# A graph layer on one core: order of VectorE's range arithmetic, the bias rows of the fold, and the sum of two result halves

**Profiler page.** How to read it: one execution, slowest core, us unless ns; L and a number is a source line. 1 busy time by engine, 2 the same in 40 slices (tenths; PEclk the granted TensorE clock), 3 DMA queues, 4 the chain that set the end, 5 groups by cost and what they waited for, 6 DMA issues and landing times. The chain is left out here.

```text
span 1839.5 us, 26004 instructions
## 1 busy us (share of the span) xinstructions
PE 1628.3 (89%) x8978; PEld 1348.1 (73%) x8978; DVE 1050.0 (57%) x2262; ACT 591.9 (32%) x1024; POOL 188.0 (10%) x183
## 2 busy tenths in 40 slices
PE   4488979979999799999999999999999883899993
PEld 3366734448888589888889888998898773788882
DVE  7924689985553255545544554555467765455551
ACT  3022267763332022212211221122133322455551
POOL 0800000000000044410000000000100112122121
PEclk9789989989999999999999999999999986899997
DMA  5600140004442143312011210111110217799995
GB/s 155 206 1 6 45 152 22 19 18 172 171 171 92 56 131 92 95 53 89 22 42 47 70 48 31 53 49 36 40 59 27 71 60 268 245 332 331 335 320 129
DMA packets 97811, 200.40 MB, mean 109 GB/s; under 512 B 5757, under 2 KB 8573, under 8 KB 97685
## 3 DMA queue, kind: packets, MB, share of 16 engines
q1 hardware_dynamic: 75758, 150.53, 24.4%
q0 software_dynamic: 8592, 22.45, 5.2%
q10 hardware_dynamic: 13399, 26.64, 4.2%
HBM read 148.94 MB, written 55.77 MB: 111 GB/s over the span
## 5 line engine op out<-in xcount | busy, mean ns | idle before, releaser
L602 PE MATMUL c_acc<-c_src_hot,c_dst_hot 125*128 125x313 bf16 x852 | 145.3, 306 | 21.9 <-DVE c_src_hot L544 16.6
L1608 ACT ACTIVATE a_score<-a_score,a_shift 125x1254 f32<-125x1254 f32 x40 | 53.8, 1346 | 301.2 <-DVE a_shift L1702 301.2
L602 PEld LDWEIGHTS c_acc<-c_src_hot,c_dst_hot 125*128 125x128 bf16 x852 | 69.6, 106 | 94.7 <-DVE c_src_hot L544 68.8
L2464 DVE TENSOR_TENSOR e_down_lo<-e_weights,e_down_hi 128x512 fp32r<-128x512 f32 x128 | 79.9, 687 | 81.6 <-ACT e_down_hi L2411 81.5
L2524 PEld LDWEIGHTS e_mid_bank<-e_rows_t,e_weights 128*128 128x128 f32 x1024 | 122.1, 196 | 3.7 <-ACT e_rows_t L2394 0.2
L2524 PE MATMUL e_mid_bank<-e_rows_t,e_weights 128*128 128x98 f32 x1024 | 121.7, 279 | 0.0
L544 DVE TENSOR_SCALAR c_src_hot<-g_side_no,g_col 125x625 bf16<-125x625 f16 x355 | 116.6, 381 | 0.0
L1806 PE MATMUL a_bank_c<-xnT_hi,a_query_w_hi 128*128 (+1 forms) x320 | 94.7, 296 | 8.6 <-DVE a_query_w_lo L1668 8.6
L1806 PE MATMUL a_bank_c<-xnT_lo,a_query_w_hi 128*128 (+1 forms) x320 | 92.7, 290 | 0.0
L1806 PE MATMUL a_bank_c<-xnT_hi,a_query_w_lo 128*128 (+1 forms) x320 | 92.4, 289 | 0.0
L1847 PE MATMUL a_bank_a<-a_value_hi,a_prob_t_hi 125*125 125x512 f32 x200 | 81.1, 406 | 0.0
(11 more groups left out here) (403 smaller groups left out, 4015.7 us busy)
## 6 DMA issues: line engine op xcount, KB each, us to landing
e_weights<-in_L_ffn_W SPq DMA_DIRECT2D x64, 1024.0 KB, 14.2
a_count<-counts_dram SPq DMA_DIRECT2D x40, 305.2 KB
a_hold<-hidden_dram ACTq DMA_DIRECT2D x18, 500.0 KB
hidden_dram<-a_hold ACTq DMA_DIRECT2D x15, 500.0 KB
slots_in_dram<-m_zero_rows SPq DMA_DIRECT2D x1, 6296.5 KB
e_rows<-slots_in_dram SPq DMA_DIRECT2D x32, 196.8 KB
f_query_raw<-in_L_gnn_Wq SPq DMA_DIRECT2D x4, 1024.0 KB
f_key_raw<-in_L_gnn_Wk SPq DMA_DIRECT2D x4, 1024.0 KB, 7.4
```

Source lines behind the costliest of these rows:

```text
L602: ins = pe.matmul(acc[w % 2][:, i, 0:cols.stop - cols.start], dst_hot[:, ring, :, k], src_hot[:, ring, k, cols], start=opens and k == 0, s ...
L1608: act.activation(score[t][:, :], score[t][:, :], ACT.Exp, bias=shift[:, t:t + 1], scale=SCALE).then_inc(exp_done, 1)
L2464: ins = dve.tensor_tensor(down_t[k % 2][1][:, c, :], down[k][:, c, :], down_t[k % 2][0][:, c, :].bitcast(F32), ALU.subtract)
```

**Timings so far.**

| what | us |
|---|---|
| median of 3 runs (1841.1 to 1844.3) | 1844.26 |
| the profiled execution's own time | 1841.22 |
| its span | 1839.5 |
| TensorE busy | 1628.3 (89%) |
| VectorE busy | 1050.0 (57%) |
| ScalarE busy | 591.9 (32%) |
| GpSimd busy | 188.0 (10%) |
| mean granted clock of TensorE | 0.949 |
| mix: last matmul of the first keys, of the second value row, end | 52.5, 64.9 |
| mix: VectorE idle behind the last key top | 11.98 |
| fold: last bias matmul starts, first of ten row sums stored | 576.6, 613.0 |
| `out<-acc_odd_dram`, 2500 KB, issued at 1804.3, from issue to landing | 10.2 |
| `out<-acc_dram` accumulating, 2500 KB, from issue to landing | 15.0 |
| `value_fold<-value_fold_dram`, 1024 KB into SBUF, from issue to landing | 7.1 |

**Computes.**

```python
xn = _layernorm(x)
# graph attention; x_attn has 4 x 512 columns
x_attn = agg + xn @ Wskip + bskip            # agg: attention over the edges, values xn @ Wv + bv
h = x_attn @ Wlin + blin + x_attn[:, :512]
# linear attention
k = softmax(k, axis=-2)                      # over the nodes: needs the largest key of each feature
context = einsum('bhnd,bhne->bhde', k, v)
# experts
y = segment_sum(gathered * w[:, None], token)
out = x1 + y
```

**Patch.** The call of `make_spans` moves behind the four key tops. The fold makes both bias rows of a head in one chain of matmuls with a stationary operand of two columns; the rows are gathered in two partitions, stored to DRAM in the last head and spread over 125 partitions by transfers. The last expert's rows go to the odd table; both tables are loaded into SBUF in three pieces, added by VectorE and stored.

```diff
...
         self.load_bias_row(sp, 0)
-def stage_fold(nc, inputs, folded, ident, xnT, fold_bias, row_shift, value_bias, hidden):
+def stage_fold(nc, inputs, folded, ident, xnT, fold_bias, row_shift, value_bias, bias_dram, hidden):
...
+        skip_bias = product_row[0:TOK, :]
+        bias_rows = value_bias[0:2, :, :]
+        bias_total = product_row[0:2, :]
...
             for i in range(2):
                 sp.wait_ge(stored[i], 32)
                 folded.load(sp, i, 0)
+            sp.wait_ge(head_rows_read, HEADS + 1)
+            sp.wait_ge(bias_total_ready, 1)
+            sp.dma_start(bias_dram[0:HEADS, :].unsqueeze(0), bias_rows[0:1, :, :]).then_inc(bias_stored, 16)
+            sp.dma_start(bias_dram[HEADS:HEADS + 1, :], product_row[1:2, :]).then_inc(bias_stored, 16)
+            sp.wait_ge(bias_stored, 32)
+            sp.dma_start(skip_bias, bias_dram[HEADS:HEADS + 1, :].to_broadcast([TOK, D])).then_inc(skip_bias_loaded, 16)
+            sp.dma_start(value_bias[:, :, :], bias_dram[0:HEADS, :].unsqueeze(0).to_broadcast([TOK, HEADS, D])
+                         ).then_inc(value_bias_loaded, 16)
             for t in range(NT):
                 sp.wait_ge(row_read, t + 1)
                 sp.dma_start(hidden[TOK * t:TOK * (t + 1), :], hidden_row[t % 2]).then_inc(row_stored[t % 2], 16)
             for i in range(2):
                 sp.wait_ge(row_stored[i], 16 * NT // 2)
+            sp.wait_ge(value_bias_loaded, 16)
         @block.scalar
         def _(act):
...
             dve.tensor_tensor(bias_pair[:, :, 1, :], bias_col[:, :, :], bias_pair[:, :, 0, :].bitcast(F32),
                               ALU.subtract).then_inc(pair_ready, 1)
             dve.wait_ge(pair_ready, 1)
-            dve.wait_ge(lin_bias_loaded, 16)
             dve.sem_inc(head_rows_read, 1)
             def bias_products(h, u):
...
             def head_inputs(h):
-                dve.wait_ge(head_rows_read, 2 * h + 1)
+                dve.wait_ge(head_rows_read, h + 1)
                 dve.tensor_copy(bias_now[:, :, :, :], bias_pair[:, :, :, bass.ds(h * DC, DC)].bitcast(F32)
                                 ).then_inc(now_ready, 1)
...
                     ins = dve.tensor_tensor(lin[1][:, c, :], lin_raw[:, c, :], lin[0][:, c, :].bitcast(F32), ALU.subtract)
                 ins.then_inc(lin_ready, 1)
-                dve.wait_ge(head_rows, 2 * h + 1)
-                dve.tensor_copy(value_bias[:, bass.ds(h, 1), :].rearrange("p o n -> p (o n)"), row_bank[0][0:TOK, :]
+                dve.wait_ge(head_rows, h + 1)
+                dve.tensor_copy(bias_rows[:, bass.ds(h, 1), :].rearrange("p o n -> p (o n)"), row_bank[0][0:2, :]
                                 ).then_inc(head_rows_read, 1)
-                dve.wait_ge(head_rows, 2 * h + 2)
-                dve.tensor_tensor(lin_bias[:, :], row_bank[1][0:TOK, :], lin_bias[:, :], ALU.add).then_inc(head_rows_read, 1)
+                if last:
+                    dve.wait_ge(head_rows_read, HEADS + 1)
+                    link(dve.tensor_tensor(bias_total, bias_rows[:, 0, :], bias_rows[:, 1, :], ALU.add))
+                    link(dve.tensor_tensor(bias_total, bias_total, bias_rows[:, 2, :], ALU.add))
+                    dve.tensor_tensor(bias_total, bias_total, bias_rows[:, 3, :], ALU.add).then_inc(bias_total_ready, 1)
                 if not last:
                     for u in range(DC):
                         turn_part(0, u, 16 * h + 16)
...
             link(dve.tensor_copy(shift_pair[:, :, 0, :], shift_col[:, :, :]))
             dve.tensor_tensor(shift_pair[:, :, 1, :], shift_col[:, :, :], shift_pair[:, :, 0, :].bitcast(F32),
                               ALU.subtract).then_inc(shift_pair_ready, 1)
-            dve.wait_ge(head_rows_read, 2 * HEADS + 1)
+            dve.wait_ge(lin_bias_loaded, 16)
+            dve.wait_ge(skip_bias_loaded, 16)
+            link(dve.tensor_tensor(lin_bias[:, :], skip_bias, lin_bias[:, :], ALU.add))
             for t in range(NT):
                 dve.wait_ge(rows_done, t + 1)
                 if t >= 2:
...
                 pe.wait_ge(lin_ready, h + 1)
                 pe.wait_ge(now_ready, h + 1)
-                for i in range(2):
-                    pe.wait_ge(head_rows_read, 2 * h + i)
-                    for j in range(DC):
-                        for n, (x, y) in enumerate(PARTS):
-                            ins = pe.matmul(row_bank[i][0:TOK, :], bias_now[:, i, x, j:j + 1].to_broadcast([P, TOK]),
-                                            lin[y][:, j, :], start=(j == 0 and n == 0), stop=(j == DC - 1 and n == 2))
-                    ins.then_inc(head_rows, 1)
+                pe.wait_ge(head_rows_read, h + 1)
+                for j in range(DC):
+                    for n, (x, y) in enumerate(PARTS):
+                        ins = pe.matmul(row_bank[0][0:2, :], bias_now[:, :, x, j], lin[y][:, j, :],
+                                        start=(j == 0 and n == 0), stop=(j == DC - 1 and n == 2))
+                ins.then_inc(head_rows, 1)
                 pe.wait_ge(turn_ready, 16 * h + 16)
                 if not last:
                     pe.wait_ge(raw_loaded[0], 16 * h + 32)
...
                 turn_part(0, u, 0)
             heads(pe, head)
             pe.wait_ge(shift_pair_ready, 1)
-            pe.wait_ge(head_rows_read, 2 * HEADS + 1)
+            pe.wait_ge(head_rows_read, HEADS + 1)
             for m, shift_rows_bank in enumerate((*row_bank, bias_bank)):
                 for c in range(DC):
...
                                              wt[1][0][:, f, :].bitcast(F32), ALU.mult, ALU.subtract
                                              ).then_inc(row_ready, 1)
-            edges.make_spans(dve)
             top(0)
             top(1)
             turn(0)
             top(2)
             turn(1)
             top(3)
+            edges.make_spans(dve)
             turn(2)
             turn(3)
             for u in range(TURNS, CONTEXTS):
...
+
+        def flat(dram):
+            return dram[0:N, :].rearrange("n c -> (n c)").rearrange("(p m) -> p m", p=P)
+
+        PIECE = DC * D
+        pieces = []
+        for c in range(3):
+            cols = slice(PIECE * c, min(PIECE * (c + 1), N * D // P))
+            pieces.append((cols, *(w[c][:, :, :].rearrange("p c n -> p (c n)")[:, 0:cols.stop - cols.start] for w in (up, down))))
         @block.sync
         def _(sp):
...
                     inputs.load(sp, 1, e + RING, k)
                     sp.wait_ge(tag_ready, e + 1)
                     load_rows(e + RING, k)
-            sp.wait_ge(scattered[1], 16 * (E // 2 - 1))
-            sp.dma_start(out_rows.rearrange("n c -> (n c)").rearrange("(q m) -> q m", q=16),
-                         acc_odd[0:N, :].rearrange("n c -> (n c)").rearrange("(q m) -> q m", q=16)).then_inc(copied, 16)
+            sp.wait_ge(mid_done, E)
+            sp.wait_ge(scattered[0], 16 * (E // 2))
+            for c, (cols, even, odd) in enumerate(pieces):
+                sp.dma_start(even, flat(acc_rows)[:, cols]).then_inc(even_loaded[c], 16)
+            sp.wait_ge(down_ready, E)
+            sp.wait_ge(scattered[1], 16 * (E // 2))
+            for c, (cols, even, odd) in enumerate(pieces):
+                sp.dma_start(odd, flat(acc_odd)[:, cols]).then_inc(odd_loaded[c], 16)
+            for c, (cols, even, odd) in enumerate(pieces):
+                sp.wait_ge(summed, c + 1)
+                sp.dma_start(flat(out_rows)[:, cols], even).then_inc(stored[c], 16)
+            for c in range(len(pieces)):
+                sp.wait_ge(stored[c], 16)
         @block.gpsimd
         def _(pool):
...
                         pool.wait_ge(join.acc_stored[i], 16 * ((NG + 1 - i) // 2))
                 if e >= 2:
                     pool.wait_ge(scattered[e % 2], 16 * (e // 2))
-                if e == E - 1:
-                    pool.wait_ge(scattered[0], 16 * (E // 2))
                 pool.indirect_dma_start(
-                    out=(acc_rows if e == E - 1 else (acc_rows, acc_odd)[e % 2])[:, :],
+                    out=(acc_rows, acc_odd)[e % 2][:, :],
                     out_offset=bass.IndirectOffsetOnAxis(ap=tags[:, e % RING, 1:2].bitcast(U32), axis=0),
                     in_=out[e % 2][:, :], in_offset=None, compute_op=ALU.add).then_inc(scattered[e % 2], 16)
-            pool.wait_ge(copied, 16)
-            pool.wait_ge(scattered[1], 16 * (E // 2))
-            pool.dma_start(out_rows.rearrange("n c -> (n c)").rearrange("(q m) -> q m", m=2000),
-                           acc_rows[0:N, :].rearrange("n c -> (n c)").rearrange("(q m) -> q m", m=2000),
-                           accum_op=ALU.add, max_dma_last_dim=8000).then_inc(added, 16)
-            pool.wait_ge(added, 16)
         @block.scalar
         def _(act):
...
                     expert(i, k, False)
             for k in range(RING):
                 expert(E // RING - 1, k, True)
+            for c, (cols, even, odd) in enumerate(pieces):
```

(16 more changed lines are left out.)

**Forecast.** The prediction took TensorE's 30.02 us wait behind GpSimd's hold of VectorE as the main cost. Its terms, 30 + 2 + 11 + 0 = 43 us off 1844.3, gave 1801 us, range 1792 to 1811.

**Effect.** Faster: a run takes 2.5% less time than it did.

| kernel | median us | runs | lowest to highest |
|---|---|---|---|
| before | 1844.28 | 4 | 1841.1 to 1850.37 |
| after | 1798.12 | 4 | 1796.85 to 1799.63 |

The ratio is 0.9746, with a 95% interval of 0.972 to 0.9773: 2.5% faster, 46 us by the medians. The profiled executions have spans of 1839.5 us and 1797.1 us, 42.4 us apart; the profiled execution before was 3 us faster than the median, the one after 0.8 us slower.

The account below looks back on a forecast made before the run.

Parts of the forecast that it names:

- The hold, read from one long row: Mix stage: GpSimd's tables hold VectorE's L246 for 37.74 us and TensorE stands idle behind it; moving it gives back 30 us.
- Tops and copies are not held: Mix stage: the first key top can start near 52 us, and ScalarE frees the bank near 64.5 us.
- The milder rival: Mix stage: only the copy of the turned keys is held, until 85.5 us, giving 1810 us; no separate chance given.
- Two more microseconds from the clock: Mix stage: TensorE's restart at clock 0.57, matmuls of 0.63 us against 0.40 us in the fold, gives some 2 us more.
- Fold, 11 us: Fold: half of the 24 bias matmuls a head remain, saving 2.8 us a head, 11 us in all.
- zero, give or take 3 us: Kernel end: earlier first transfer, but about 25 us to load both tables and store, landing at 1836 or 1837 us as before.

**Why the time fell by 46 us, and where the prediction was off.**

The main cause is the mix stage. Before, GpSimd wrote twenty number tables one after the other from 46.97 us on, 38.51 us long, and VectorE's one-source operation on 20x110 elements (line L246, 0.21 us of work) stood for 37.74 us until the last of them was done. The key tops stood behind it in VectorE's queue, ScalarE's exponentials behind the tops, its copies behind those, and TensorE stood idle for 30 us. Moving the spans' arithmetic behind the tops, and nothing else, took the kernel from 1842.58 to 1811.4 us. That it is the hold and not the order was shown from two sides: with the order kept and GpSimd's tables made to wait for the spans the kernel took 1810.71 us, and with order and tables kept and the two one-source operations that were held written with two sources it took 1813.73 us.

The prediction forecast 1801 us (1792 to 1811) and 1798.12 us were measured. Point by point:

- **The hold, read from one long row.** The prediction took the 37.74 us of L246 as a hold by GpSimd and the 30 us of TensorE as its price. Right, and shown as above. The Trainium skill says in "SBUF — State Buffer", section "Who interferes with whom", that GpSimd and VectorE's second pair of SBUF ports are one, that a VectorE operation in a two-port mode waits for a GpSimd instruction that holds this pair, and that an operation with two SBUF inputs contends only with a GpSimd instruction that reads SBUF. By that rule the tables, which only write, hold a one-source operation in a two-port mode and not its two-input form. The runs agree: L246 was held for 37.74 us, and L247, the next one-source operation of the spans, for 37.45 us once L246 passed; with two inputs each took 0.26 us. That L247 runs in a two-port mode is not shown by its own speed, 0.27 us with GpSimd at rest against 0.26 us with two inputs. One thing was worse than one instruction's length: a table takes 1.93 us on average, and the waiting operation found no turn between any two of the remaining ones.
- **Tops and copies are not held.** The prediction said that the first top would start near 52 us, in the midst of the tables. It started at 51.99 us. The milder rival, that the copy of the turned keys out of PSUM would be held until 85.5 us, did not happen either: it ran at 73.88 us, amid the tables, in 1.56 us for its two pieces.
- **Two more microseconds from the clock.** The prediction counted 2 us for TensorE's slow restart behind the 30 us wait, at a granted clock of 0.57. That restart went, and by the last transposes of the keys 31.5 us were gained, of 32 forecast. Then TensorE's clock fell to 0.50 between 117 and 122 us, where the same work had 1.00 before, and again to 0.66 behind 136 us: 4.4 us were given back before the end of the linear attention. The prediction left out that other stretches may turn low. But this loss is not a price of the change: with L246 alone rewritten, where the tops stand as late as before, the clock fell at both places too (0.50 and 0.66), and with both held operations rewritten, where they stand as early as after, it stayed at 1.00. From the last transposes to the first query rows it took 23.4 or 23.5 us in four of the eight traces (the whole change, the spans moved alone, the tables later, L246 alone rewritten) and 20.6 or 20.7 us in the other four. Ahead of the first place TensorE had been busy 2.69 of 4.5 us after and 2.70 us before; why one execution was throttled and another not, the runs do not show. It differs between executions of one kernel as well: of the four after, those with a mean clock of 0.956 and 0.957 took 1797.33 and 1796.85 us, those with 0.952 took 1798.9 and 1799.63 us.
- **Fold, 11 us.** With half of the bias matmuls a head was to take 2.8 us less, four heads 11 us. Mechanism and size were right: 2.78 us instead of 5.55 us a head, and between the first and the last product of the fold 38.1 - 27.3 = 10.8 us were gained. The transfers that spread the two bias rows cost no wait. The prediction had the kernel keep all 11 us, and 2.4 us were lost again by the first matmul of the attend stage. From the first to the last of the ten row sums it took 26.05 us instead of 24.96 us, because VectorE waited for the store of the row two before it in six of ten, where before it did in one; and the last store was waited for 4.8 us instead of 3.7 us. With the fold alone changed the same six waits appear, and from the last product of the fold to the attend stage it takes 49.9 us in both kernels with the new fold, against 47.4 to 47.6 us in the six without it. The stores have the same size as before; why they land later was not tried. With the fold alone changed the kernel took 1833.6 us against 1844.99 us.
- **End, "zero, give or take 3 us".** This is the term that was mis-sized: with the end alone changed the kernel took 1838.37 us against 1842.58 us (2.2 to 6.8 us by the interval), and by the traces of the whole change 5.6 us were gained behind the last expert product. The start was right: the first load is issued 1.6 us behind the last expert's rows, which is 1811 us in the times of the kernel before. Two sizes were off. The first is that of loading both tables, adding and storing, about 25 us in the prediction "at the pace of the copy" of the odd table into the output, 2.5 MB in 10.2 us. That pace does not give 25 us: three times 10.2 us is 30.6 us, an end at about 1842 us and a loss of 2 us. Measured were 1797.1 - 1774.44 = 22.7 us: from 1777 us on the transfers moved 344 to 438 GB/s, into SBUF and out of it alike, so that the 25 us came near by luck. The second: the prediction compared the landing of the new stores with the landing of the accumulating transfer at 1836 or 1837 us, while the kernel before ended at 1839.5 us: its last packets were done by 1836 us and the end came 3.5 us later, against some 1 us behind the last packets after.

The tables by stretches show both paces. First the accumulating transfer before, then the loads after; the last column is GB/s, the one ahead of it the mean busy share of the 16 DMA engines:

```profile
1827.00:1830.00 3.00, 0.00 (x0) 0.00 (x0) 0.00 (x0) 0.00 (x0) 0.00 (x0) 0.50 1.04 216
1830.00:1833.00 3.00, 0.00 (x0) 0.00 (x0) 0.00 (x0) 0.00 (x0) 0.00 (x0) 0.50 1.04 216
...
1836.00:1837.00 1.00, 0.00 (x0) 0.00 (x0) 0.00 (x0) 0.00 (x0) 0.00 (x0) 0.50 0.00 0
```

```profile
1780.00:1783.00 3.00, 0.00 (x0) 0.00 (x0) 0.00 (x0) 0.00 (x0) 0.00 (x0) 0.50 0.99 410
1783.00:1786.00 3.00, 0.00 (x0) 0.00 (x0) 0.00 (x0) 0.00 (x0) 0.00 (x0) 0.50 1.04 438
```

The DMA engines are full in both (the share beside 1), and the accumulating transfer moves half as many bytes in that time.

The sum forecast was 43 us and 42.4 us lie between the two spans (46 us between the medians). That they are so close is luck, as the errors offset one another: some 5 us less in the mix stage, 2.6 us less in the fold, 5.6 us more at the end, and about 1 us elsewhere. The miss in the mix stage is for the most part the low clock, which the run with both held operations rewritten did not have (32.7 us gained by the last transposes, 32.6 us by the first query rows); the terms of fold and end are borne out by the runs that changed them alone.

**What to carry to other kernels.**

A tiny operation of VectorE with a duration of tens of microseconds that ends when a series of GpSimd instructions ends was a hold here, and what it costs is found behind it in VectorE's queue: look for one-source operations on SBUF data beside long GpSimd work, and either let the two run one after the other, or write the operation with two sources, all of them on the stretch and not only the first. A rewrite that changes nothing in the time may only have handed the hold to the next operation, and one look at the timeline tells. When the end of a kernel is changed, compare the ends of the kernels and not the landings of transfers. And before a low stretch of the granted clock is put down to a change, look for it in traces of kernels that lack the change.

**What was not expected of the hardware.**

- The hold can outlast one GpSimd instruction: twenty tables of 1.93 us on average held L246 for 37.74 us, without a turn for VectorE between them.
- It need not last for a whole series. Ahead of the tables GpSimd clears three buffers, and the spans' first two one-source operations on 20x110 elements, L232 and L233, 0.26 us each with GpSimd at rest, took 0.47 and 0.33 us there. They ended within 0.1 us or so of the end of the first clearing, and the second took 0.65 us instead of 0.53 us. With the fold alone changed they took 0.93 and 0.80 us, ended just behind the second clearing, and it was the third that took 0.65 us. What sets whether VectorE gets a turn was not tried. The rows before:

```profile
45.34 0.53 POOL L1937 MEMSET m_context_hi<- 128x512 f32 x1 [42.78 <-POOLq L295]
45.80 0.65 POOL L1937 MEMSET m_context_lo<- 128x512 f32 x1
...
45.45 0.47 DVE L232 TENSOR_SCALAR g_over<-g_reach_row,g_window 20x110 f32<-20x110 f32 x1 [1.41 <-PEq L295]
45.65 0.33 DVE L233 TENSOR_SCALAR g_over<-g_reach_row,g_window 20x110 f32<-20x110 f32 x1
```

- An operation of VectorE whose second operand is one value a partition from SBUF (L247, 0.27 us on 20x110 elements with GpSimd at rest, where L246 with a constant takes 0.21 us) is held as well, 37.45 us; on 20x1 elements the one-source form with a constant (L241, L249, L250) passed in 0.14 us amid the tables.
- With two columns instead of 125 the weight load of a bias matmul took 83 ns instead of 186 ns, and the matmul of 512 columns stayed at 397 ns; 24 of them took 5.55 us and twelve 2.78 us, so that only their number counted.
- Two tables of 2500 KB loaded, added and stored through SBUF took 22.7 us from the first issue to the end, in which 7.5 MB moved; the accumulating transfer from DRAM to DRAM alone took 15.0 us for 2500 KB and another 3.5 us from its last packet to the end.
